# A Mamba-2 mixer loop: transposes moved beside the within-chunk product, which comes one slot later

### Which function is being tuned?

```python
proj = hidden_states @ in_proj_w.T
gate, xBC, dt = jnp.split(proj, [INTER, INTER + CONV_DIM], axis=-1)
conv = conv1d(xBC, conv_w, padding=[(K - 1, 0)])  # depthwise, 4 taps
xBC = silu(conv + conv_b)
x, Bm, Cm = jnp.split(xBC, [INTER, INTER + NG * SS], axis=-1)
...
scores = jnp.einsum('bclhn,bcshn->bchls', Cc, Bc) * Lmat   # Lmat = exp(cs_l - cs_s), masked
Y = jnp.einsum('bchls,bcshp->bclhp', scores, xdt)          # and the state between chunks
Y = Y + x * D
yg = y * silu(gate)
rstd = rsqrt(mean(square(yg of one group)) + EPS)
return (yg * rstd * norm_w) @ out_proj_w.T
```

### What does the change do?

On TensorE the order in a slot becomes: projection, gate of tile q - 2, output product of tile q - 6, transposes of tile q - 3, within-chunk product of tile q - 4; before, the transposes of tile q - 3 stood between projection and gate, and the within-chunk product was also that of tile q - 3. The gate of tile 0 moves from slot 1 to slot 2, the output products come one slot later. x and the gate get three buffers. VectorE does the three taps with nothing between them and the two halves of the scores in two slots. ScalarE takes the copies of C·B and of the parameters from VectorE.

```diff
-        xs = at("xs", LOOP + 8192, [2, 512])
+        xs = at("xs", LOOP + 8192, [3, 512])
-        sg = at("sg", LOOP + 48128, [2, 512])
+        sg = at("sg", LOOP + 50176, [3, 512])
...
 # ScalarE
+            def parameters(g, p, d):
+                at_least(act, S["lo_done"], CT * (d - 1))
+                nc.scalar.activation(par[:, p, :], par_all[:, bass.ds(g, 1), :].rearrange("p a n -> p (a n)"), ACT.Copy).then_inc(S["par_ready"], 1)
+                nc.scalar.activation(gb[:, p], bias_t[:, 4 * p:4 * p + 4, bass.ds(g * GH, GH)], ACT.Copy).then_inc(S["par_ready"], 1)
+            def copy_cb(d, b):
+                act.wait_ge(S["cb_done"], 2 * d + b + 1)
+                at_least(act, S["sc_done"], 2 * CT * d)
+                nc.scalar.activation(cbm[:, b, :], PS[:, (BT, BY)[b], 0:SPAN], ACT.Copy).then_inc(S["cbm_ready"], 1)
...
+                    if q >= 4:
+                        copy_xT(d, q - 4)
+                    elif q < 2 and after_first:
+                        copy_xT(d - 1, CT - 2 + q)
+                    elif q == 3:
+                        copy_cb(d, 0)
+                        copy_cb(d, 1)
+                    if q >= 5:
+                        high_y(p, d, q - 5)
+                        squares(d, q - 5)
+                    elif q < 3 and after_first:
+                        high_y(1 - p, d - 1, CT - 3 + q)
+                        squares(d - 1, CT - 3 + q)
+                    first_tap(p, d, q)
+                    tile = {2: 0, 3: 1}.get(q, q - 3)
+                    if q >= 5 or q in (2, 3):
+                        decay(p, d, tile, 0)
+                    elif q == 0 and after_first:
+                        decay(1 - p, d - 1, CT - 1, 0)
+                    if q >= 2:
+                        gate_tanh(d, q - 2)
+                    conv_tanh(d, q)
+                    if q >= 5 or q in (2, 3):
+                        decay(p, d, tile, 1)
+                    elif q == 0 and after_first:
+                        decay(1 - p, d - 1, CT - 1, 1)
+                    if q >= 5:
+                        high_o(d, q - 5)
+                    elif q < 3 and after_first:
+                        high_o(d - 1, CT - 3 + q)
+                    if q == 6 and not last:
+                        parameters(g if p == 0 else g + 1, 1 - p, d + 1)
...
 # VectorE
+                    if q >= 5:
+                        y_sum(p, d, q - 5)
+                        gated(d, q - 5)
+                    elif q < 3 and after_first:
+                        y_sum(o, e, CT - 3 + q)
+                        gated(e, CT - 3 + q)
+                    if q >= 4:
+                        scores(d, q - 4, 1)
+                    elif q < 2 and after_first:
+                        scores(e, CT - 2 + q, 1)
+                    if q >= 5:
+                        low_y(p, d, q - 5)
+                    elif q < 3 and after_first:
+                        low_y(o, e, CT - 3 + q)
+                    for n in (1, 2, 3):
+                        tap(p, d, q, n)
+                    if q == 4 and after_first:
+                        for j in range(4):
+                            add_out(o, e, j)
+                    if q >= 3:
+                        scores(d, q - 3, 0)
+                    elif q == 0 and after_first:
+                        scores(e, CT - 1, 0)
+                    if q == 3 and after_first:
+                        mean_square(e)
+                    if q >= 2:
+                        gate(d, q - 2)
                     silu(d, q)
...
 # TensorE
                     x_proj(g, p, d, q)
-                    if q == 0:
-                        if after_first:
-                            x_transposes(d - 1, CT - 1)
-                            out_product(d - 1, CT - 3)
-                            within(d - 1, CT - 1)
-                    elif q == 1:
-                        gate(g, p, d, 0)
-                        if after_first:
-                            out_product(d - 1, CT - 2)
-                    elif c == 0:
-                        products_cb(d)
-                        if after_first:
-                            out_product(d - 1, CT - 1)
-                            square_sums(d - 1)
-                    else:
-                        x_transposes(d, c - 1)
-                        gate(g, p, d, c)
-                        if c >= 3:
-                            out_product(d, c - 3)
-                        within(d, c - 1)
+                    if q >= 2:
+                        gate(g, p, d, q - 2)
+                    if q == 3 and after_first:
+                        square_sums(d - 1)
+                    if q >= 6:
+                        out_product(d, q - 6)
+                    elif q < 4 and after_first:
+                        out_product(d - 1, CT - 4 + q)
+                    if q == 2:
+                        products_cb(d)
+                    if q >= 3:
+                        x_transposes(d, q - 3)
+                    elif q == 0 and after_first:
+                        x_transposes(d - 1, CT - 1)
+                    if q >= 4:
+                        within(d, q - 4)
+                    elif q < 2 and after_first:
+                        within(d - 1, CT - 2 + q)
...
 # TensorE, behind the last double
             x_transposes(PAIRS - 1, CT - 1)
+            within(PAIRS - 1, CT - 2)
+            out_product(PAIRS - 1, CT - 4)
             out_product(PAIRS - 1, CT - 3)
             within(PAIRS - 1, CT - 1)
```

More of the change, by code:

```diff
@@ L73, in program @@
         wo_hi, wo_lo, wo_raw = at("wo_hi", WO_HI, [2, HID], F32R), at("wo_lo", WO_LO, [2, HID], F32R), at("wo_raw", WO_LO, [2, HID])
-        acc = at("acc", LOOP, [2, 2, SEQ])
+        acc = at("acc", LOOP + 0, [2, 2, SEQ])
         thc = at("thc", LOOP + 4096, [512])
         thg = at("thg", LOOP + 6144, [512])
-        xs = at("xs", LOOP + 8192, [2, 512])
[L79 to L83, removed]
-        sg = at("sg", LOOP + 48128, [2, 512])
+        xs = at("xs", LOOP + 8192, [3, 512])
+        bc = at("bc", LOOP + 14336, [2, 512])
+        xT = at("xT", LOOP + 18432, [2, 4, 128])
+        cbm = at("cbm", LOOP + 22528, [2, SPAN])
+        csb = at("csb", LOOP + 25600, [2, 2, 2, SPAN])
+        E = at("E", LOOP + 37888, [2, 2, 2, SPAN])
+        sg = at("sg", LOOP + 50176, [3, 512])
         yn_hi, yn_lo = at("yn_hi", LOOP + 56320, [2, 512], F32R), at("yn_lo", LOOP + 60416, [2, 512], F32R)
@@ L121, in program @@
             "conv_step silu_done y_done yg_done lo_done sc_done sg_ready cbm_ready ms_ready o_added "
-            "id_done tanh_done xT_ready exp_done gth_done hi_done sq_done wo_high wx_high wg_high "
+            "g_seen id_done tanh_done xT_ready exp_done gth_done hi_done sq_done wo_high wx_high wg_high "
             "wo_split wx_split wg_split sqs_done rms_ready "
@@ L260, in _, with double @@
             sp.wait_ge(S["ffn_in"], 3)
-            load_cs(0, 0, 0, 0)
-            def double(g, p, d, more_weights, last=False):
+            def double(g, p, d, more_weights):
                 for q in range(XT):
[L266 to L272, removed]
+                    if q < 2:
+                        load_cs(g, p, d, q)
+                    elif q in (3, 4):
+                        load_cs(g, p, d, q - 1)
+                    elif q >= 6:
+                        load_cs(g, p, d, q - 2)
                     if more_weights:
@@ L275, in double @@
                         load_x(g + 1, q)
[L276 to L285, removed]
+                        if q >= 2:
+                            sp.wait_ge(S["g_done"], CT * d + q - 1)
+                            if q == 2:
+                                sp.sem_inc(S["g_seen"], 1)
+                            load_g(g + 1, q - 2)
+                    if q >= 4:
+                        load_o(g, d, q - 4)
+                    elif q < 2 and not (isinstance(d, int) and d == 0):
+                        load_o(g if p == 1 else g - 1, d - 1, CT - 2 + q)
             double(0, 0, 0, False)
@@ L292, in _ @@
             double(NG - 1, 0, PAIRS - 2, False)
-            double(NG - 1, 1, PAIRS - 1, False, last=True)
-            load_o(NG - 1, PAIRS - 1, CT - 1)
+            double(NG - 1, 1, PAIRS - 1, False)
+            for c in (CT - 2, CT - 1):
+                load_o(NG - 1, PAIRS - 1, c)
             sp.wait_ge(S["x_done"], XT * PAIRS)
@@ L449, in _, with double @@
                 split_g(0, c)
-            def double(g, p, d, more_weights, last=False):
+            def double(g, p, d, more_weights):
                 after_first = not (isinstance(d, int) and d == 0)
                 for q in range(XT):
[L455 to L467, removed]
+                    if q >= 5:
+                        add_squares(d, q - 5)
+                    elif q < 3 and after_first:
+                        add_squares(d - 1, CT - 3 + q)
+                    if q in (1, 2):
+                        mask_cs(d, q - 1)
+                    elif q >= 4:
```

(119 more changed lines are left out.)

### Where does the old version spend its time?

One profiled execution on the slowest core, in us unless ns is written; L12 is line 12 of the kernel. 1 busy time (PEld: TensorE's weight loads), 2 busy tenths in 40 slices (PEclk: granted clock), 3 DMA queues, 4 the chain that ended last, 5 costly groups with the idle time before them and its releaser, 6 DMA issues.

```text
span 1975.8 us, 30114 instructions
## 1 busy us (share of the span) xinstructions
PE 1839.7 (93%) x9452; PEld 1409.6 (71%) x9452; DVE 1400.2 (71%) x1972; ACT 1155.0 (58%) x2354; POOL 777.0 (39%) x693
## 2 busy tenths in 40 slices
PE   3899997999999999999999999999999999996777
PEld 2687875777777777777777777777777777774333
DVE  6644445788778686977786778778776877775655
ACT  3443345667676765757675767566756666572231
POOL 1830122346335524553363346335533562332211
PEclk9899998999999999999999999999999999998897
DMA  2233533344234423432342244234424342222001
GB/s 83 75 111 107 144 106 102 103 124 152 81 126 132 138 66 123 145 112 80 123 160 86 92 134 155 68 115 132 144 68 137 123 139 80 91 86 84 0 0 42
DMA packets 172626, 206.00 MB, mean 104 GB/s; under 512 B 11601, under 2 KB 116433, under 8 KB 172370
## 3 DMA queue, kind: packets, MB, share of 16 engines
q1 hardware_dynamic: 172498, 204.32, 33.0%
HBM read 200.35 MB, written 3.93 MB: 103 GB/s over the span
## 4 chain that ended last, share of the span: by engine, by line
PE 69%; issue 11%; DVE 9%; ACT 4%; POOL 4%; DMA 2%; SPq 1%; DVEq 0%; POOLq 0%; ACTq 0%
PE PS L1211 19%; PE PS L1265 15%; PE PS L1221 12%; PE PS L1254 7%; PE PS L1170 7%; PE PS L1179 3%; DVE acc L890 3%; PE PS L1232 2%; DMA csb<-cs_rows 2%; ACT acc L593 1%; DVE E L909 1%; POOL small L350 1%; POOL wx_lo L319 1%; DVE total L939 1%; POOL lstat L501 1%
## 5 line engine op out<-in xcount | busy, mean ns | idle before, releaser
L890 DVE SCALAR_TENSOR_TENSOR acc<-PS,par,acc 128x510 f32<-128x510 f32 (+2 forms) x480 | 356.1, 742 | 237.8 <-ACT acc L593 236.6
L615 ACT ACTIVATE E<-csb,gb 128x256 f32<-128x256 f32 (+1 forms) x1024 | 381.2, 449 | 89.0 <-PE PS L1254 78.2
L319 POOL TENSOR_TENSOR wo_lo<-wo_raw,wo_hi 128x512 fp32r<-128x512 f32 x128 | 164.3, 1284 | 503.1 <-ACT wo_hi L639 503.1
L1211 PE MATMUL PS<-xn_hi,wx_hi 128*128 128x512 f32 x640 | 269.1, 420 | 32.4 <-DVE acc L890 17.6
L909 DVE TENSOR_TENSOR E<-E,cbm 128x768 f32<-128x768 f32 x256 | 293.4, 1151 | 0.0
L1211 PE MATMUL PS<-xn_lo,wx_hi 128*128 128x512 f32 x640 | 253.5, 396 | 0.0
L1211 PE MATMUL PS<-xn_hi,wx_lo 128*128 128x512 f32 x640 | 252.7, 395 | 0.0
L599 ACT ACTIVATE thc<-acc 128x512 f32<-128x512 f32 x160 | 101.1, 632 | 206.4 <-DVE acc L890 206.4
L337 POOL TENSOR_TENSOR sqsum<-sqsum,sq 128x512 f32<-128x512 f32 x112 | 145.0, 1295 | 188.8 <-ACT sq L634 187.3
L1221 PE MATMUL PS<-xn_hi,wg_hi 128*128 128x512 f32 x512 | 211.2, 412 | 0.0
L1254 PE MATMUL PS<-E,xT 128*64 128x256 f32 (+1 forms) x2048 | 200.3, 334 | 8.3 <-DVE E L909 6.4
(11 more groups left out here) (171 smaller groups left out, 3387.5 us busy)
## 6 DMA issues: line engine op xcount, KB each, us to landing
csb<-cs_rows SPq DMA_DIRECT2D x128, 768.0 KB, 5.1
wo_raw<-out_wT_in SPq DMA_DIRECT2D x128, 256.0 KB, 2.7
wx_raw<-in_wT_in SPq DMA_DIRECT2D x80, 256.0 KB, 2.9
wg_raw<-in_wT_in SPq DMA_DIRECT2D x64, 256.0 KB, 2.9
xb_raw<-gate_wT_in SPq DMA_DIRECT2D x28, 256.0 KB, 3.0
xb_raw<-up_wT_in SPq DMA_DIRECT2D x28, 256.0 KB, 3.3
dw_raw<-down_wT_in SPq DMA_DIRECT2D x28, 256.0 KB, 2.6
total<-hid_in SPq DMA_DIRECT2D x2, 1024.0 KB, 6.5
```

The lines of the kernel that those rows point to most:

```text
L319: nc.gpsimd.tensor_tensor(lo, value, hi.bitcast(F32), ALU.subtract).then_inc(done, 1)
L615: a = nc.scalar.activation(E[:, c % 2, b, h, ROWS[s]], csb[:, c % 2, h, b, ROWS[s]], ACT.Exp, bias=gb[:, p, 2 * b + s, 2 * c + h:2 * c + h ...
L890: nc.vector.scalar_tensor_tensor(out=dst, in0=by_batch(PS[:, BX, :])[:, :, 0:SEQ - k], scalar=tap_par(p, t, 3 - k), in1=dst, op0=ALU.mult, ...
L1211: a = mm(PS[:, BX, :], (wx_hi, wx_lo)[hw][:, t, k, :], (xn_hi, xn_lo)[hx][:, k, p * HALF:(p + 1) * HALF], start=k == 0 and n == 0, stop=k ...
```

### How long did it take before?

| | |
|---|---|
| median of 3 runs | 1977.35 us (1975.87 to 1979.71) |
| the profiled execution | 1977.62 us, span 1975.8 us |
| TensorE busy | 1839.7 us (93%) |
| VectorE busy | 1400.2 us (71%) |
| ScalarE busy | 1155.0 us (58%) |
| GpSimd busy | 777.0 us (39%) |
| TensorE busy, 900 to 1000 us | 98.79 us, granted clock 1.00 |
| TensorE busy, 1000 to 1100 us | 96.79 us, granted clock 0.98 |

### What was expected?

TensorE was taken as the bound in the loop over groups. Switching 13, waits for scores 6 and taps 3 off, less 6 for the deeper pipeline and 2 for ScalarE's copies: 14 us off, 1963 us, range 1948 to 1980.

### Faster or slower?

New time over old: 1.0045, so close to no change.

The change made the kernel slower: 1986.72 us (median of 6 runs, 1983.4 to 1991.52) against 1978.26 us before (6 runs, 1975.87 to 1979.71), a ratio of 1.0045 with a 95% interval of 1.0029 to 1.0060. The profiled execution took 1984.43 us, with a span of 1982.6 us against 1975.8 us. In the lines of after L1185 is the x projection, L1195 the gate projection, L1206 the transposes, L1228 the within-chunk product, L1239 the output product, L897 a tap, L942 an add of the finished output, L921 `y_sum`, L926 its product with the gate, L931 the low part of y.

What follows compares the result with a forecast made beforehand.

Steps and rivals of the forecast that it cites:

- can only gain what TensorE spends on switching and on waiting: Loop over groups: a steady slot is matmuls end to end on TensorE, with the same products, so only switching and waiting can shrink.
- Switching: TensorE, transposes directly before the within-chunk product: one change of matmul kind fewer per slot, 0.1 us for 128 slots, 13 us off.
- Waits for scores and taps: TensorE: 6 us off waits for scores before the within-chunk product, 3 us off waits of x projections for taps.
- the 6.8 us that the forecast laid to short slots at the turn of a double: Part of 17.6 us TensorE waits for taps before x projections; 3 us off because the taps run in a row.
- the forecast's 22 us for 16: The forecast's gains over the loop: 13 us from switching, 6 us from waits for scores, 3 us from waits for taps.
- The deeper pipeline: One more slot in the first double, one more chain of sum, gate, square and low part at the end: 6 us added.
- one wait of 10.8 us for the taps: Largest part of the 17.6 us TensorE waits for taps before x projections; the forecast took nothing off it.
- The 14.8 us in 6 waits for issue: TensorE's waits for issue, taken to be the six turns of the loop and to stay.
- ScalarE's extra copies: ScalarE, given more copies, may delay a first tap at the turn of a pair: 2 us added.
- The strongest way to the other side: Switch cost unchanged; short slots 0 and 1 stall each of 16 doubles by 1.5 us, about 1990 us; slower given 0.15.

### Why was the prediction wrong?

The forecast was 1963 us, 14 us less than before; the kernel went to 1986.7 us, 8.5 us more.

The main cause is a wait that the sum had no term for. A double is ten slots, one for each projected tile; in each double but the first, the four adds of the finished output (2.72 us on VectorE) now stand in slot 4 behind the taps, in the last slot before VectorE must begin summing y. Slots 4 and 5 have no output product and are TensorE's shortest with a gate, 7.56 us, while VectorE has some 7 us to do once the projected tile reaches it, 3.9 us into slot 4. So the sum of tile 0, the first of the 8 tiles of x, starts 3.2 us into slot 5 in one of the two doubles of a group (p = 0) and 3.7 us in the other (p = 1). Its low part and the taps follow late, and TensorE loses 1.5 us (p = 0) or 1.9 us (p = 1) in slot 5: 24.1 us in 14 doubles and 1.4 us in the last. With the four adds put at the end of slot 5, with all else of the change kept, the kernel took 1962.5 us (ratio to before 0.9908, against 1.0045): 24 us less than the change as it stood by the medians and 27 us by the two ratios, with intervals of 3 and 4.5 us to either side. In its trace slot 5 is shorter by 1.50 and 1.77 us. That shows the cause and, within those intervals, its size.

That this last time is the forecast's 1963 us is luck: the terms of the sum did not come out, as the points below show, and their errors cancel.

Point by point:

- That TensorE is the bound, and that the change "can only gain what TensorE spends on switching and on waiting", was right as a frame, and the step that followed from it was wrong: that the waits of after would be those of before, less some. The sum has no term for what VectorE does in a slot, and none for a new wait for it. VectorE, busy 71% of the span, has room, 4.3 us idle up to the first tap of slot 4, but the adds stand behind the taps.
- Switching was to give 0.1 us a slot, 13 us. A full slot went from 10.33 to 10.29 us, so it is 0.04 to 0.06 us (the second from slot 3 of p = 0 before, 7.62 us, and slot 4 after, 7.56 us, with the same matmuls): 5 to 8 us in 128 slots.
- Waits for scores and taps were to give 9 us. Outside slot 5 the 14 doubles gained 17.7 us in all. TensorE's waits in them, those at the turns of the loop left out, were 11.0 us before, 10.3 us of it at the end of slot 3 and in slot 4; all of these are gone, and the 20.9 us of waits after are all in slot 5 or at its end. Of the 6.8 us that the forecast laid to short slots at the turn of a double, 3.1 us were in the first double and 3.7 us ahead of the projection of slot 4 for p = 1. Together the two terms brought 17.7 us in 14 doubles, where the forecast's 22 us for 16 make 19 us.
- The deeper pipeline was to cost 6 us at the two ends. The end did cost: with the last projections done, the within-chunk product of tile 6 waits 3.05 us for the low part of tile 5, and the output product of tile 4, which stands behind it in TensorE's order, does not fill the time, though its low part was ready at 1777.4 us and its weights at 1783.9 us (no run puts it ahead); and the span ends 186 us behind the output product of tile 5 in both kernels, since the loads for the next layer are issued behind the load that waits for that product. But the first double became 9.1 us shorter: one wait of 10.8 us for the taps, which the sum left as it was, stood there and fell to 3.6 us. The 4.2 us of work moved from the first double to the end (an output product and a within-chunk product) cancel between the two, so both ends together cost 0.6 us, with the last double's wait in slot 5 among it.
- The 14.8 us in 6 waits for issue were to stay as six turns of the loop. They did stay (16.4 us), but only five are turns, 13.3 us before and 14.9 us after; the sixth, 1.55 us, stands ahead of the very first projection.
- ScalarE's extra copies were to cost 2 us. No row shows TensorE waiting for them.
- The strongest way to the other side was said to be a stall of 1.5 us a double in short slots that cannot hide the taps, 1990 us. Its size was right (1.5 and 1.9 us); its place was slots 0 and 1, which lost nothing (7.58 and 7.23 us for p = 1, against 7.79 and 8.30 us before), and it was given too small a chance. Slots 4 and 5 are as short, and I did not add up VectorE's work for them. Nor does its time follow from the sum: without the 13 us of switching and with 16 stalls of 1.5 us, the other terms as they stood give 2000 us.

The end of the changed kernel in its chain (start us, us, line), with the within-chunk product of tile 6 (L1228) behind 3.05 us in which TensorE did nothing:

```profile
1784.73 3.05 issue
1787.78 2.43 PE PS L1228 x16
```

The first double before, in the chain: ScalarE's exponentials, which wait for GpSimd's mask (L346) and that for a load, stand ahead of the first tap (L593).

```profile
297.23 7.85 DMA csb<-cs_rows
...
305.25 1.12 POOL csb L346
...
307.88 0.67 ACT acc L593
```

After, the first tap (L597 there) stands ahead of the exponentials and starts over 7 us earlier, with slot 0 of the first double at 6.6 us instead of 13.8 us:

```profile
300.48 0.79 ACT acc L597
```

### What carries over to other kernels?

When work is moved by a slot in a software pipeline, add up each engine's work slot by slot, from the moment its input is there, for the short slots at the turn first: an engine that is 70% busy over the span can still be the one that ends a slot. Work that nothing needs soon (here the four adds, due only before the output products start again in slot 6) belongs behind what the bound engine waits for next, and moving it has to look one slot further, or the wait is paid there: behind the taps it left 1971 us, behind the gate and the SiLU 1962.5 us. A change that loses may hold a gain: all but the place of these four adds was worth 0.9%.

### What did the hardware show beside that?

VectorE's instructions with two operands in SBUF take longer when they meet GpSimd's splits of weights into high and low parts (L316 below; L912 is half of a tile's scores, L916 the gate, L903 the SiLU). The timeline of the changed kernel, slot 5 of a double with p = 1:

```profile
984.90 0.95 DVE L912 TENSOR_TENSOR E<-E,cbm 128x768 f32<-128x768 f32 x1
984.92 2.09 POOL L316 TENSOR_TENSOR wg_lo<-wg_raw,wg_hi 128x512 fp32r<-128x512 f32 x1
...
985.77 0.68 DVE L916 SCALAR_TENSOR_TENSOR sg<-thg,PS 128x512 f32<-128x512 f32 x1
...
986.37 1.19 DVE L903 SCALAR_TENSOR_TENSOR xs<-thc,acc 128x512 f32<-128x512 f32 x1
```

The split, 1.29 us for the same shape at 976.85 us, takes 2.09 us: it begins beside the scores and is longer by about what is left of them. The SiLU, 0.68 us in slot 5 with p = 0, takes 1.19 us and ends 0.55 us behind the split. The gate between them, with one operand in PSUM, keeps its 0.68 us. The Trainium skill, "SBUF — State Buffer", section "SBUF: two separate sides", calls the port pair that these two engines share "an exclusive lock, not a bandwidth split", taken by a VectorE instruction with two SBUF inputs against a GpSimd one that reads SBUF; these rows agree. The longer SiLU accounts for the 0.4 us that slot 5 of p = 1 lost beyond that of p = 0, and in the run with only the fourth add moved to slot 5 scores of 1.53 us instead of 0.95 us are why slot 5 of p = 1 gained only 0.08 us.

The small parameter copies that ScalarE took over (128 x 66 and 128 x 64 elements) take 0.24 us each there; on VectorE, in the kernel before, they took 1.29 and 0.76 us on average in the loop. That is GpSimd's splits again: each copy that met a split ended with it, to within 0.05 us, and the second copy took only 0.18 us in the doubles in which no split followed the first.

At each turn of the loop TensorE stands still for about 3 us, and what follows differs from turn to turn. In the run with the adds behind the taps of slot 5, two slots 0 with the same work (us, TensorE and weight loads, VectorE, ScalarE and GpSimd busy with counts, granted clock, DMA share, GB/s):

```profile
849.41:859.67 10.26, 10.26 (x44) 7.92 (x44) 4.38 (x7) 3.59 (x9) 1.22 (x1) 0.72 0.10 24
...
1037.34:1044.89 7.55, 7.55 (x45) 5.90 (x45) 4.19 (x7) 3.35 (x8) 1.27 (x1) 1.00 0.15 44
```

Behind a wait of 3.06 us the granted clock averaged 0.72, a part of the slot at the lower of the two levels, and the slot took 10.26 us; behind a wait of 3.01 us it stayed at 1.00 and the slot took 7.55 us. Five turns with up to 2.7 us each at stake are enough for the spread of one kernel's runs (8 us for the changed kernel). In the ten runs of the kernel with the adds behind the taps of slot 5 the time goes with the mean granted clock: 1967.9 to 1969.2 us in the three fastest at 0.974 or 0.975, 1974.4 to 1976.2 us in the three slowest at 0.972. That the turns make it was not measured.
